# Five changes in a one-core Perceiver kernel: paired maximum products, wide gathers on two queues, 32-row linear attention, a two-level block solve, and unread products in waits

## What was changed

- First stage: the two heads of a pair stand in separate halves of the partitions (rows 0 to 47 and 64 to 111, zeros between), and a maximum product of each half uses 64 rows. Each slot of the stack is written to DRAM separately, and gathered with one DMA of 48 rows per half, on the queues of SyncE and ScalarE. ScalarE takes the values' copies over from VectorE, GpSimd the split of the queries.
- Second stage: scores use 32 rows at a time into 8 banks; the weighing makes the output transposed in four column groups, with ones in place of the values for the denominator.
- Fifth stage: the tokens of a chunk are in four blocks of four. The 4x4 blocks are inverted beforehand; a chunk is four block solves and three block row sums, with token order innermost in the layout. The state's sum runs in TensorE, sums for the last norm as well.
- In waits of the first stage and of all others, TensorE makes products that nobody reads (`keep_busy`, `fill`). They are 16, 12, 11, 4, 2, 3 and 3, 32, 4, 32, 2, 38, 12, 38, 14, 10 and 16 products of 128x512 in bf16 at their places from the second stage to the last.

The diff, cut to its core (what the loop of the chunks did before stands in the kernel above):

```diff
+            def write_keys(part, first, last):
+                sp.wait_ge(s[f"k{part}_done"], last)
+                cols = slice(512 * first, 512 * last)
+                to = k_dram[SLOTS_K[part], :, cols].rearrange("s p k -> p s k")
+                sp.dma_start(to, Kpart[part][:, None, cols].to_broadcast(list(to.shape))).then_inc(s["k_out"], 16)
+            def gather_even(first, last, b, n):
+                keys = slice(SK * b, SK * (b + 1))
+                sp.dma_start(Kst[MAXROW:MAXROW + 2, first:last, keys],
+                             ins["ones"][:, None, 0:SK].to_broadcast([2, last - first, SK])).then_inc(kst_in[n], 16)
+                sp.dma_start(Kst[stack_rows(0), first:last, keys], k_of_head[0, :, first:last, keys]
+                             ).then_inc(kst_in[n], 16)
...
+            sp.wait_ge(s["q_out"], 16 * 3)
+            for hh in range(2):
+                sp.dma_start(Qst[stack_rows(hh), :, hh, :, :].rearrange("r pair b q -> r pair (b q)"),
+                             q_dram.rearrange(by_head, d=8, hh=2)[hh]).then_inc(kst_in[0], 16)
+            write_keys(1, 2, 4)
+            write_keys(3, 0, 2)
+            write_keys(2, 2, 4)
+            write_keys(3, 2, 4)
+            sp.wait_ge(s["k_zero"], 1)
+            sp.wait_ge(s["k_out"], 16 * 6)
+            gather_even(0, 2, 0, 0)
+            sp.wait_ge(s["pool_set"], 3)
+            gather_even(2, 4, 0, 1)
...
-            def max_score(n):
-                g, r = divmod(n, 16)
+            def max_scores(m):
+                g, r = divmod(m, 8)
                 b, hg = divmod(g, 4)
-                j, c = divmod(r, 4)
-                half, h = n // 2, 4 * hg + j
+                i, c = divmod(r, 4)
+                pair = 2 * hg + i
                 if r == 0:
-                    which, count = ((0, 24), (1, 12), (2, 6), (2, 6), (3, 6), (3, 6), (4, 6), (4, 6))[g]
+                    which, count = ((0, 5), (1, 3), (2, 3), (2, 3), (3, 3), (3, 3), (4, 3), (4, 3))[g]
                     pe.wait_ge(kst_in[which], 16 * count)
-                if n % 2 == 0 and half >= 2:
-                    pe.wait_ge(s["max_read"], half - 1)
-                m = pe.matmul(banks[:, 2 * (half % 2) + n % 2, :], Qst[0:STACK, h // 2, h % 2, b, :],
-                              Kst[0:STACK, h // 2, SK * b + 512 * c:SK * b + 512 * (c + 1)], start=True, stop=True)
-                if n % 2:
-                    m.then_inc(s["max_scores"], 1)
+                if m >= 2:
+                    pe.wait_ge(s["max_read"], m - 1)
+                for hh in range(2):
+                    half = slice(64 * hh, 64 * hh + 64)
+                    i = pe.matmul(banks[:, 2 * (m % 2) + hh, :], Qst[half, pair, hh, b, :],
+                                  Kst[half, pair, SK * b + 512 * c:SK * b + 512 * (c + 1)], start=True, stop=True)
...
+            def fill(count, bank):
+                for _ in range(count):
+                    pe.matmul(banks[:, bank, :].rearrange("p (n q) -> p n q", n=4), identb[:, :],
+                              identb[:, None, :].to_broadcast([P, 4, P]), start=True, stop=True)
...
+            def keep_busy(count, bank=6):
+                for _ in range(count):
+                    pe.matmul(banks[:, bank, :], identb[:, :], Kpart[1][:, 0:512], start=True, stop=True)
+            for m in range(8):
+                max_scores(m)
+                keep_busy(3)
+            max_scores(8)
+            keep_busy(6)
             turn_max(0)
-            for n in range(N):
+            max_scores(9)
+            keep_busy(2)
+            for n in range(0, N, 2):
                 g, k = divmod(n, KT)
                 score(n)
+                if n < 4:
+                    keep_busy(4, 7)
+                score(n + 1)
                 if n + AHEAD < N:
-                    max_score(n + AHEAD)
-                if k == KT - 1 and g + 1 < NG:
+                    max_scores((n + AHEAD) // 2)
+                if n >= 2:
+                    weigh(n - 2)
+                    weigh(n - 1)
+                if k == 12 and g + 1 < NG:
                     turn_max(g + 1)
-                if n >= 3:
-                    weigh(n - 3)
-                if k == 5 and g >= 1:
+                if k == 4 and g >= 1:
                     turn_out(g - 1)
-            for n in range(N - 3, N):
+            for n in range(N - 2, N):
                 weigh(n)
...
-            for c in range(8):
-                b, hg = divmod(c, 4)
-                pe.wait_ge(s["a0_q"], b + 1)
-                if c >= 4:
-                    pe.wait_ge(s["a0_A"], c - 3)
-                pe.matmul(banks[:, c % 4, :], phikT[:, b, :],
-                          phiqT[:, b, 4 * hg:4 * hg + 4, :].rearrange("p h t -> p (h t)"), start=True, stop=True
-                          ).then_inc(s["a0_scores"], 1)
-            for c in range(8):
-                b, hg = divmod(c, 4)
-                pe.wait_ge(s["a0_A"], c + 1)
-                for h in range(4 * hg, 4 * hg + 4):
-                    m = pe.matmul(banks[:, 6, 9 * (H * b + h):9 * (H * b + h) + 9], A0[:, b, h, :], va[:, b, h, :],
-                                  start=True, stop=True)
-            m.then_inc(s["a0_out"], 1)
-            turn_att(1)
+            for b in range(B):
+                pe.wait_ge(s["a0_q"], b + 1 if b == 0 else B)
+                for hg in range(4):
+                    rows = slice(32 * hg, 32 * hg + 32)
+                    pe.matmul(banks[:, 4 * b + hg, :], phikT[rows, b, :],
+                              phiqT[rows, b, :, :].rearrange("p h t -> p (h t)"), start=True, stop=True
+                              ).then_inc(s["a0_scores"], 1)
+            pe.wait_ge(s["a0_cols"], 1)
+            pe.wait_ge(s["a0_v"], 1)
+            for b in range(B):
+                pe.wait_ge(s["a0_A"], 4 * b + 4)
+                for bank in range(2):
+                    for hh in range(4):
+                        for hg in range(4):
+                            w = one_windows if bank == 0 else v_windows[:, b, hg, :]
+                            m = pe.matmul(banks[32 * hg:32 * hg + 32, 2 * b + bank, 0:P], w[:, 32 * hh:32 * hh + 32],
+                                          A0[:, b, 4 * hg + hh, :], start=(hh == 0), stop=(hh == 3))
...
+        def invert(eng, link, ring):
+            T = inv[ring % 2]
+            Tx = T.rearrange("p q k n -> p (q k) n")
+            k = slice(8 * ring, 8 * ring + 8)
+            for b in range(B):
+                q = slice(8 * b, 8 * b + 8)
+                eng.tensor_copy(T[:, q, :, 4:15:5], GKd[:, b, None, k, 4:15:5].to_broadcast([P, 8, 8, 3]))
+                eng.tensor_tensor(inv1.rearrange("p (q k) n -> p q k n", q=16)[:, q],
+                                  GKd[:, b, None, k, 8:14:5].to_broadcast([P, 8, 8, 2]), a1q[:, q, k, 1:3], ALU.mult)
+                i = eng.tensor_tensor(T[:, q, :, 12], GKd[:, b, None, k, 12].to_broadcast([P, 8, 8]), midq[:, q, k],
+                                      ALU.mult)
+            link(i)
+            link(eng.tensor_tensor(inv2, Tx[:, :, 4:10:5], Tx[:, :, 9:15:5], ALU.mult))
+            link(eng.tensor_tensor(Tx[:, :, 8:14:5], inv1, inv2, ALU.add))
+            eng.tensor_tensor(inv3, Tx[:, :, 13], Tx[:, :, 4], ALU.mult)
+            link(eng.tensor_tensor(inv4, Tx[:, :, 14], inv1[:, :, 0], ALU.mult))
+            link(eng.tensor_tensor(inv3, inv3, inv4, ALU.add))
+            return eng.tensor_tensor(Tx[:, :, 12], Tx[:, :, 12], inv3, ALU.add)
+        def weigh_rows(eng, c, R):
+            return eng.tensor_tensor(PQ[R].rearrange("p (b i) r s -> p b i r s", b=B),
+                                     V[c % 2][R].rearrange("p (b i) s -> p b i s", b=B)[:, :, :, None, :].to_broadcast(
+                                         [P, B, 8, 4, 4 * R]),
+                                     GQo[R][:, :, c, None, :, :].to_broadcast([P, B, 8, 4, 4 * R]), ALU.mult)
...
+            def own_block(c, R, y):
+                T = inv[c // 2 % 2][:, :, 4 * (c % 2) + R, :].rearrange("p q (r s) -> p q r s", r=4)
+                link(dve.tensor_tensor(turned, T, y[:, :, None, :].to_broadcast([P, 16, 4, 4]), ALU.mult))
+                return dve.tensor_reduce(E[c % 2][:, :, 4 * R:4 * R + 4], turned, AX_X, ALU.add)
+            def fade(c, R, dst, src, n):
+                return dve.tensor_tensor(dst, src, cumq[:, :, c, R, 4:5].to_broadcast([P, 16, n]), ALU.mult)
+            def spread(c, R, dst):
+                return dve.tensor_tensor(dst, E[c % 2][:, :, 4 * R:4 * R + 4], sufq[:, :, c, R, :], ALU.mult)
+            def rows_k(c, R):
+                n = 4 * R
+                Pr = Pm[:, 0:64 * n].rearrange("p (q r s) -> p q r s", q=16, r=4)
+                link(dve.tensor_tensor(Pr.rearrange("p (b i) r s -> p b i r s", b=B),
+                                       split(V[c % 2][R])[:, :, :, None, :].to_broadcast([P, B, 8, 4, n]),
+                                       GKo[R][:, :, c, None, :, :].to_broadcast([P, B, 8, 4, n]), ALU.mult))
```

(148 more changed lines are left out.)

665 lines of the change are left out of this document (310 added, 355 removed).

## The computation

```python
x = x + _L0_xattn_ref(_layernorm(x), ctx_1024, ctx_1024, ...)   # softmax over 2048 keys, 16 heads
x = x + _L0_attn_ref(_layernorm(x), ...)                        # S = b*S + k v^T; out = q S / (q z)
x = x + _L0_ffn_ref(_layernorm(x), ...)                         # routed spline network
x = x + _L1_xattn_ref(_layernorm(x), ctx_1024, ...)             # one head of 128
x = x + _L1_attn_ref(_layernorm(x), ...)                        # the scan below
x = x + _L1_ffn_ref(_layernorm(x), ...)                         # 2 of 8 experts

# in _L1_attn_ref, q, k, v behind a causal convolution of 4 taps and silu:
def step(S, inp):
    qt, kt, vt, at, bt = inp
    err = jnp.einsum('bhij,bhj->bhi', S, kt) - vt
    S = at[..., None] * S - bt[..., None, None] * (err[..., None] * kt[:, :, None, :])
    o = jnp.einsum('bhij,bhj->bhi', S, qt)
    return (S, o)
```

## Baseline

| what | value |
|---|---|
| median of 3 runs (lowest to highest) | 663.97 us (631.34 to 670.24) |
| span of the profiled execution | 674.7 us |
| busy PE / VectorE / ScalarE / GpSimd | 413.1 / 478.0 / 188.7 / 200.7 us |
| first stage: first scores start (L554) / last weighed products end (L568) | 50.25 / 219.6 us |
| second stage on the chain: products L639 / products L646 | 9.84 us / 11.08 us |
| VectorE maximum of 128x1024 (L1206), 64 of them | mean 1224 ns |
| ScalarE exponential of 128x512 (L954), 128 of them | mean 598 ns |
| fifth stage: VectorE product of 128x256 / strided sum 128x256 to 128x16 (L1513) | 411 / 600 ns |
| fifth stage: VectorE's last step of chunk 0 / of chunk 1 starts at (L1594) | 415.58 / 445.50 us |
| granted TensorE clock in 40 slices | 9955555555799765558899585555655555555567 |

### Profiler output for the unedited kernel

How to read it: one execution, slowest core, us unless ns; L and a number is a source line. 1 busy time by engine, 2 the same in 40 slices (tenths; PEclk the granted TensorE clock), 3 DMA queues, 4 the chain that set the end, 5 groups by cost and what they waited for, 6 DMA issues and landing times.

```text
span 674.7 us, 11776 instructions
## 1 busy us (share of the span) xinstructions
PE 413.1 (61%) x4604; PEld 234.4 (35%) x4604; DVE 478.0 (71%) x1198; ACT 188.7 (28%) x414; POOL 200.7 (30%) x467
## 2 busy tenths in 40 slices
PE   5749999999999367227778372553626254340154
PEld 1513333333344137114657241442515244230042
DVE  5864443444572572763389879999999999999945
ACT  2204333334467100104288462111121221010101
POOL 2400020000000000000056985756749484661300
PEclk9955555555799765558899585555655555555567
DMA  6598940000000700000000000000000000000000
GB/s 206 132 168 173 128 104 1 1 1 1 1 2 2 311 0 1 0 0 0 1 2 3 0 2 0 2 1 1 2 1 3 0 2 1 1 3 0 0 0 8
DMA packets 6970, 21.41 MB, mean 32 GB/s; under 512 B 1266, under 2 KB 3058, under 8 KB 6514
## 3 DMA queue, kind: packets, MB, share of 16 engines
q1 hardware_dynamic: 6914, 20.66, 13.2%
HBM read 16.00 MB, written 3.67 MB: 29 GB/s over the span
## 4 chain that ended last, share of the span: by engine, by line
DVE 49%; PE 40%; issue 4%; ACT 3%; DMA 2%; SPq 1%; DVEq 0%; ACTq 0%
PE banks L568 9%; PE banks L554 9%; DVE arena L1572 7%; DVE Qf L1558 7%; DVE arena L1508 6%; PE banks L529 6%; DVE arena L1513 5%; DVE arena L1450 3%; PE banks L646 2%; PE banks L745 2%; DVE arena L243 1%; PE banks L639 1%; PE banks L685 1%; DMA arena<-k_parts_dram 1%; PE banks L903 1%
## 5 line engine op out<-in xcount | busy, mean ns | idle before, releaser
L1206 DVE TENSOR_REDUCE mx<-banks 128x1 f32<-128x1024 f32 x64 | 77.9, 1224 | 70.5 <-PE banks L529 70.3
L954 ACT ACTIVATE PT<-banks 128x512 f32<-128x512 f32 x128 | 76.5, 598 | 115.9 <-PE banks L554 114.6
L409 POOL TENSOR_TENSOR ctxT<-arena 128x256 f32<-128x256 f32 x16 | 11.5, 732 | 251.6 <-ACT arena L1015 251.5
L529 PE MATMUL banks<-arena,Qst 96*128 96x512 bf16 x128 | 69.5, 561 | 9.1 <-DMA arena<-k_parts_dram 5.9
L568 PE MATMUL banks<-PT,arena 128*32 128x128 f32 x1024 | 73.7, 367 | 0.3 <-ACT OT L947 0.3
L243 POOL TENSOR_TENSOR arena<-arena 128x16 f32<-128x16 f32 (+12 forms) x104 | 46.9, 486 | 80.1 <-DVE arena L1572 80.1
L554 PE MATMUL banks<-Qst,arena 98*128 98x256 bf16 x256 | 67.6, 360 | 3.9 <-DVE Qst L1220 3.9
L389 POOL TENSOR_TENSOR arena<-arena 128x16 f32<-128x16 f32 (+14 forms) x120 | 59.7, 497 | 0.0
L238 POOL TENSOR_TENSOR arena<-arena 128x16 f32<-128x16 f32 (+14 forms) x120 | 52.1, 443 | 10.8 <-issue 8.5
L1572 DVE TENSOR_REDUCE arena<-Qf 128x16 f32<-128x16 f32 (+15 forms) x128 | 49.4, 386 | 2.6
L859 PE MATMUL banks<-Qst,ctxT 64*32 64x64 f32 x384 | 11.6, 310 | 62.4 <-DVE Qst L1538 62.4
(11 more groups left out here) (314 smaller groups left out, 754.9 us busy)
## 6 DMA issues: line engine op xcount, KB each, us to landing
arena<-k_parts_dram SPq DMA_DIRECT2D x18, 256.0 KB, 13.0
k_parts_dram<-arena SPq DMA_DIRECT2D x6, 512.0 KB, 10.4
ctxT<-ctxT_dram SPq DMA_DIRECT2D x4, 512.0 KB, 6.7
arena<-ctx_dram SPq DMA_DIRECT2D x1, 2048.0 KB, 8.1
arena<-w_a_dram SPq DMA_DIRECT2D x1, 2048.0 KB, 12.5
PT<-w_a_dram SPq DMA_DIRECT2D x1, 1024.0 KB, 14.5
arena<-arena SPq DMA_DIRECT2D x12, 64.0 KB, 2.4
arena<-k_parts_dram SPq DMA_DIRECT2D x6, 128.0 KB, 4.4
```

Source lines behind the costliest of these rows:

```text
L529: m = pe.matmul(banks[:, 2 * (half % 2) + n % 2, :], Qst[0:STACK, h // 2, h % 2, b, :], Kst[0:STACK, h // 2, SK * b + 512 * c:SK * b + 512 ...
L954: act.activation(PT[:, n % 4, :], banks[:, 4 + n % 2, :], ACT.Exp).then_inc(s["probs"], 1)
L1206: dve.tensor_reduce(mx[:, m // 8, m % 8:m % 8 + 1], banks[:, 2 * (m % 2):2 * (m % 2) + 2, :], mybir.AxisListType.XY, ALU.max).then_inc(s[" ...
```

## Expected

TensorE was taken to bound the first stage and VectorE the fifth. The terms summed as 674.7 - 62 - 67 - 22 - 10 + 3 = 517 us, stated as 515, range 480 to 565.

## On the chip

Change in run time: -16.0%.

The changed kernel takes 533.53 us (median of 4 runs, 531.57 to 535.61); the kernel before took 651.37 us in the same runs (631.34 to 670.24). The ratio is 0.8404 with a 95% interval of 0.8329 to 0.8479. The profiled execution of before (674.7 us, mean clock 0.639) was one of its long ones, while the ratio goes by its short ones (631.3 and 638.8 us): beside these about 101 us are gained, beside the profiled one 142.1 us (against a span of 532.6 us), and to which stages the 41 us between belong no trace shows.

A forecast was written before the change was run, and what follows sets the result against it.

The forecast's parts named there:

- the first stage: First stage, TensorE the limit: about 0.78 us a step, 128 steps ending near 155 us instead of 219.6, about 62 us less.
- the chunks of the fifth: Fifth stage, VectorE busy 214 of 221 us: eight new chunks take near 153 us, about 67 us less.
- the other terms: Outside the first stage: fifth stage 67 us less, stages between 22 less, last 50 us 10 less, chunk preparation 3 gained.
- the dependent chain: Fifth stage: the instructions of one new chunk that wait on each other, about 10 us; the rest 9 to 10.
- The price of a new chunk: Fifth stage: 20.5 us a chunk instead of 29.9, with some 40 instructions instead of about 100, sums over neighbouring elements.
- some contention: Fifth stage: unsized allowance within the 20.5 us a chunk, beside a chain of about 10 us and 9 to 10 more.
- the paired maximum products: First stage: two heads' maximum products share one slot of about 0.3 us; part of the 62 us less.
- TensorE kept occupied from the start: First stage: TensorE stays occupied and, with the clock up, a step costs about 0.78 us; part of the 62 us less.
- The preparation of the chunks: Ahead of the fifth stage's solve: entered as +3 us in the sum, though worded as a gain of 3.
- The stages between: Between first and fifth stages, 112 us: lose most of two linear-attention products' 21 us, a little by clock; 22 us less.
- The way to slower: Whole kernel: clock stays low, unread products delay real ones, GpSimd contention eats the solve's gain; about 685 us, slower chance 0.02.

## Looking back

### Why the prediction was right, and where its steps missed

The time was forecast as 515 us, 480 to 565, and came out at 533.5. Two stages were to carry the gain, and did: of the 142.1 us between the profiled executions the first stage gave 74.2 and the chunks of the fifth 56.5. That the sum came so near is in part luck: the first stage gave 12 us more than forecast, which offset nearly half of the 28 us by which the other terms missed.

The sum had slips of its own. From 219.6 to 155 us are 64.6 us, not 62; eight chunks of 20.5 us are 164 us, and 153 holds for seven chunks and a last one of the dependent chain of 10 us alone, as the stretch is cut here. VectorE had 74 instructions a chunk, not about 100, and has 38.

**Main cause, one half: the block solve of the fifth stage.** Its chunks took 222.2 us before and 165.7 after, 56.5 us less, by the traces of the two kernels: VectorE is the limit in both (214 of 221 us busy, then 157 of 167), with 594 instructions in the one and 305 in the other. The solve was not put into the kernel before by itself. The price of a new chunk, 20.5 us by the rates of sums over neighbouring elements, held: with GpSimd's later inverses left out, chunks take 20.7 us on average. Mis-sized was the term "some contention": beside those inverses a VectorE product of 512 elements took 1.11 us instead of 0.69, a sum of the same elements 0.69 in both cases, and chunks took 22.2 us on average. Leaving the inverses out shortened the stretch of the chunks by 9.2 us, most of the 12.7 us by which it exceeded the 153 us forecast, and the kernel by 11.7 us. The Trainium skill's page "SBUF — State Buffer", section "Who interferes with whom", says that a VectorE instruction with two SBUF inputs contends with a GpSimd instruction that reads SBUF, and that a reduction does not; this trace agrees.

**Main cause, other half: the order of TensorE's steps in the first stage.** The forecast had the stage ending near 155 us with 0.78 us a step; it ended at 145.4, with 0.78 us a step from an earlier start (scores from 45.8 us, not 53). The number was good by luck, as the reason given for it was wrong. It named two causes, the paired maximum products and TensorE kept occupied from the start by products that nobody reads. Without the unread products of this stage the changed kernel takes 531.6 us, no longer; with the pair's products one after the other it takes 535.2 us, 1.7 more. Not named was the order. The old one does one step at a time (two score products, one maximum product, four weighing products), the new one two (four, two, eight). Put alone into the kernel before, the new order takes it from 655.2 to 619.1 us by the medians, 14 us below its two shortest runs; the old order put into the changed kernel costs 30 us (563.7). The order acts twice:

- It lets the clock rise. In the profiled execution of before the old order, started at the lower level, stayed there for 126 us with TensorE busy for 124 of them; the new order, started there, was at the upper level some 4 us later, and with it alone the four runs lie within 9 us of each other instead of the seven of before within 51. In the changed kernel, though, the old order kept the upper level it started with, as the kernel before did from 178 us on; why it keeps the level there, and from below took so long to reach it, stays open. So its 30 us there are not the clock's.
- It has fewer changes of shape between products. At the upper clock two steps take 2.00 us with six changes (the old order in the changed kernel), 1.80 with four (the kernel before, once its clock was up), 1.55 with two (the new order in the kernel before): by an estimate from these times 0.1 to 0.13 us for each change. Pairing saves the 0.21 us of a second product, but brings in a change to half the rows: three changes, 1.44 us. The Trainium skill's page "TensorEngine Tiling (Array Packing)", section "Key Properties", says that changing the tiling mode drains TensorE; these step times are in line with that.

The wide gathers are, by the traces, most of the rest of this stage's gain: with the order alone the kernel before waits for gathers (6.8 us ahead of its maximum products, then half idle from 80 to 90 us) and ends the stage at 160.3 us, 15 us after the changed kernel; of these some 4 are the pairing's. The gathers were not undone by themselves, so this share is argued, not shown.

**The preparation of the chunks: forecast +3 us, measured +13.9.** This step failed. The 3 us were given without a working, and the clock was not counted: TensorE's 16 turns and spreads of the chunks' gram matrices ran at the lower level, 1.51 us each instead of 0.88 before, 10.1 us in all. With 34 unread products put ahead of them they take 0.88 us again and the kernel 523.1 us, 10.4 less.

**The stages between: forecast -22 us, measured -19.** The products of the linear attention gave most of it, as forecast: 20.9 us on the chain became 6.9 us even without unread products. With the unread products the clock is 0.95 there and 0.90 in the last 43 us, without them 0.66 and 0.74; leaving out all of them behind the first stage costs 8.8 us, 4.5 of it up to the fifth stage.

**The way to slower** (clock down, unread products in the way, contention) was put at 685 us. It didn't come as a whole; its contention came, at 9 to 12 us.

### What to carry to other kernels

A TensorE stage at the lower clock can be busy in every microsecond and stay there; before adding products that nobody reads, group products of the same shape, which raised the clock here (655.2 to 619.1 us by the medians) and saved, by estimate, 0.1 us at every change. Where unread products do help is a pause just ahead of dense TensorE work on the chain, as with the gram matrices; price each stage at the clock in which it will start. Before giving GpSimd work beside a VectorE-bound chain, count VectorE's products of two SBUF operands: here they paid (1.11 us instead of 0.69) and sums did not.

### What the runs showed of the hardware that was not expected

- The same work ran at either clock level, by what came ahead of it. The 16 turns and spreads of gram matrices, with TensorE busy 4.00 of every 4 us, stayed at 0.50 for 20 us in the changed kernel, and ran at 1.00 when 34 unread products came ahead. The Trainium skill's page "TensorE: Matmul & The Clock Gate", section "What's actually happening", says that activity releases the throttle; the turns behind the unread products agree, the 20 us at 0.50 with TensorE busy throughout do not.
- Under the old order in the kernel before, after unread products had raised the clock, a pause of 2.5 us was followed by a fall to 0.50, and it took some 60 us to rise again. Under the new order in that kernel, with TensorE idle for 4.5 of the 10 us from 80 to 90 us, it was back at 0.99 in the next 10 us. Each is one execution.
- One VectorE product of 512 elements with a bf16 result, 0.68 us at its shortest, took 4.74 us while GpSimd made one product of 2048 elements (4.95 us). It stands on the chain just ahead of the gram matrices' turns; in the kernel before the longest of these products took 1.93 us.
